# The second attention's residual added in PSUM, copies per half, and idle products moved

## What was changed

The two halves get PSUM banks of their own. The transposed contexts are signalled per half; ScalarE copies the first and VectorE the second. TensorE multiplies h by the identity into the half's bank and adds the product with w_o there. VectorE's statistics and normalisation read that bank, and a copy of both banks into h follows the statistics. The transpose, the copy with weight and bias, and the gate's products go per half. Idle products: 2 ahead of the last tokens and 2 behind them, 8 instead of 12 behind the product with w_o, 2 instead of none behind the second transpose. Three waits now stand ahead of the last two context steps. The declaration of the new semaphore s_cT_dve is left out.

```diff
@@ -317,8 +317,10 @@
 
         TILE_BANKS, MAX_BANK, CTX_BANK = (4, 5), 7, 6
 
+        CTXT_BANKS, H_BANKS, HT_BANKS, IDLE_BANK = (0, 2), (1, 3), (7, 5), 4
+
         FETCH_PAD = 72
-        WARM = (5, 0, 6, 0, 3, 2, 7, 0, 6, 12, 0, 2, 1)
+        WARM = (5, 0, 6, 0, 3, 2, 7, 0, 6, 8, 2, 2, 1, 2)
 
         def turns_of(g):
 
@@ -914,28 +916,31 @@
                 context(g, 0)
                 tile(p, 3)
                 context(g, 1)
+            pe.wait_ge(d_weights, 6 * 16)
+            pe.wait_ge(s_hbase, 1)
+            pe.wait_ge(s_max, MH)
             context(UNITS - 1, 2)
             context(UNITS - 1, 3)
+            warm(WARM[13], IDLE_BANK)
             to_tokens(UNITS - 1)
+            warm(WARM[13], IDLE_BANK)
             pe.wait_ge(s_norm, UNITS)
             for q in range(NQ):
-                mm = nc.tensor.transpose(ps[:, 0, q * P:(q + 1) * P], ctx_t[:, q, :], ident[:])
-            mm.then_inc(s_cT_ps, 1)
-            pe.wait_ge(s_cT, 1)
-            pe.wait_ge(d_weights, 6 * 16)
+                nc.tensor.transpose(ps[:, CTXT_BANKS[q], 0:P], ctx_t[:, q, :], ident[:]).then_inc(s_cT_ps, 1)
             for q in range(NQ):
-                mm = nc.tensor.matmul(ps[:, 1, q * P:(q + 1) * P], ctxT[:, q * P:(q + 1) * P], w_o[:], start=True, stop=True)
-            mm.then_inc(s_att, 1)
-            warm(WARM[9], 3)
+                pe.wait_ge(s_cT_dve if q else s_cT, 1)
+                nc.tensor.matmul(ps[:, H_BANKS[q], 0:P], ident[:], h[:, q, :], start=True, stop=False)
+                nc.tensor.matmul(ps[:, H_BANKS[q], 0:P], ctxT[:, q * P:(q + 1) * P], w_o[:], start=False,
+                                 stop=True).then_inc(s_att, 1)
+            warm(WARM[9], IDLE_BANK)
 
 
             for q in range(NQ):
                 pe.wait_ge(s_hn, q + 1)
-                mm = nc.tensor.transpose(ps[:, 7, q * P:(q + 1) * P], hn[:, q, :], ident[:])
-            mm.then_inc(s_hT_ps, 1)
-            warm(WARM[10], 3)
-            pe.wait_ge(s_hT, 1)
+                nc.tensor.transpose(ps[:, HT_BANKS[q], 0:P], hn[:, q, :], ident[:]).then_inc(s_hT_ps, 1)
+            warm(WARM[10], IDLE_BANK)
             for q in range(NQ):
+                pe.wait_ge(s_hT, q + 1)
                 mm = nc.tensor.matmul(ps[:, 6, q * N_EXP:(q + 1) * N_EXP], hT[:, q * P:(q + 1) * P], l("w_gate"),
                                       start=True, stop=True)
             mm.then_inc(s_gate, 1)
@@ -1180,12 +1185,14 @@
                     if p == 0 and k == 3:
                         copy_keys1(3)
             act.wait_ge(s_cT_ps, 1)
-            nc.scalar.activation(ctxT[:], ps[:, 0, 0:OWN], ACT.Copy).then_inc(s_cT, 1)
+            nc.scalar.activation(ctxT[:, 0:P], ps[:, CTXT_BANKS[0], 0:P], ACT.Copy).then_inc(s_cT, 1)
 
             act.wait_ge(s_var3, 1)
             inverse_root(rstd3[:], moments3[:, :, 1], 3, eps[:], 1.0, s_std3)
-            act.wait_ge(s_hT_ps, 1)
-            nc.scalar.activation(hT[:], ps[:, 7, 0:OWN], ACT.Identity, scale=l("ln2_w"), bias=l("ln2_b")).then_inc(s_hT, 1)
+            for q in range(NQ):
+                act.wait_ge(s_hT_ps, q + 1)
+                nc.scalar.activation(hT[:, q * P:(q + 1) * P], ps[:, HT_BANKS[q], 0:P], ACT.Identity, scale=l("ln2_w"),
+                                     bias=l("ln2_b")).then_inc(s_hT, 1)
             act.wait_ge(s_gmax, 1)
             nc.scalar.activation(prob[:], prob[:], ACT.Exp).then_inc(s_gexp, 1)
             for x in range(N_EXP):
@@ -1521,19 +1528,19 @@
                 maximum(2 * (p + 2) + 1)
             copy_context(UNITS - 1)
             normalise(UNITS - 1)
-            dve.wait_ge(s_att, 1)
-            dve.wait_ge(s_hbase, 1)
-            nc.vector.tensor_tensor(h[:], ps[:, 1, 0:OWN].rearrange("p (q e) -> p q e", q=NQ), h[:], ALU.add).then_inc(s_h, 1)
-            dve.wait_ge(s_h, 1)
+            dve.wait_ge(s_cT_ps, NQ)
+            nc.vector.tensor_copy(ctxT[:, P:OWN], ps[:, CTXT_BANKS[1], 0:P]).then_inc(s_cT_dve, 1)
             for q in range(NQ):
-                ins = nc.vector.bn_stats(stats3[:, q, :], h[:, q, :])
+                dve.wait_ge(s_att, q + 1)
+                ins = nc.vector.bn_stats(stats3[:, q, :], ps[:, H_BANKS[q], 0:P])
             then(ins)
             for q in range(NQ):
                 ins = nc.vector.bn_aggr(moments3[:, q, :], stats3[:, q, :])
             ins.then_inc(s_var3, 1)
+            nc.vector.tensor_copy(h[:], ps[:, H_BANKS[0]:H_BANKS[1] + 1:2, 0:P]).then_inc(s_h, 1)
             dve.wait_ge(s_std3, 1)
             for q in range(NQ):
-                nc.vector.tensor_scalar(hn[:, q, :], h[:, q, :], moments3[:, q, 0:1], rstd3[:, q:q + 1], ALU.subtract,
+                nc.vector.tensor_scalar(hn[:, q, :], ps[:, H_BANKS[q], 0:P], moments3[:, q, 0:1], rstd3[:, q:q + 1], ALU.subtract,
                                         ALU.mult).then_inc(s_hn, 1)
 
 
```

More of the change, by code:

```diff
@@ L236, in two_layers @@
         s_keys1_ps, s_keys1, s_queries1_ps, s_queries1 = sems("s_keys1_ps s_keys1 s_queries1_ps s_queries1")
-        (s_pass1, s_max, s_split, s_maxT, s_maxrow, s_tile, s_prob2, s_ctx_ps, s_ctx, s_tok, s_norm, s_cT_ps, s_cT, s_att,
+        (s_pass1, s_max, s_split, s_maxT, s_maxrow, s_tile, s_prob2, s_ctx_ps, s_ctx, s_tok, s_norm, s_cT_ps, s_cT, s_cT_dve, s_att,
          s_hbase, s_h) = sems(
-            """s_pass1 s_max s_split s_maxT s_maxrow s_tile s_prob2 s_ctx_ps s_ctx s_tok s_norm s_cT_ps s_cT s_att
+            """s_pass1 s_max s_split s_maxT s_maxrow s_tile s_prob2 s_ctx_ps s_ctx s_tok s_norm s_cT_ps s_cT s_cT_dve s_att
             s_hbase s_h""")
```

## The program it belongs to

```python
h = x + attention(layer_norm(x, ln1_w, ln1_b), w_qkv, b_qkv, w_o, b_o)
return h + moe_ff(layer_norm(h, ln2_w, ln2_b), w_gate, w1, b1, w2, b2)
# attention ends in   ctx @ w_o + b_o
# moe_ff: softmax gate over 8 experts, the best 2 kept, gelu(t @ w1[e] + b1[e]) @ w2[e] + b2[e]
```

## Baseline

| | before |
|---|---|
| median of the timed runs | 153.67 us |
| the profiled execution | 153.84 us |
| span of its slowest core (core 4) | 151.9 us |
| span of core 3, the shortest | 150.1 us |
| spans of cores 0, 1, 2, 5, 6, 7 | 150.8, 151.2, 150.3, 151.0, 150.8, 151.5 us |
| TensorE busy, core 4 | 120.9 us (80%) |
| ScalarE, VectorE busy | 82.9 us (55%), 84.4 us (56%) |
| granted TensorE clock from 113 to 114 us, core 3 | 1.00 |
| the same, core 4 | 0.50 |

### Its profile

The page is one execution under the profiler, slowest core; times in us unless marked ns, Lnnn a source line. Parts: engine busy times, 40 slices in busy tenths (PEclk is TensorE's granted clock), DMA queues, the critical chain, the costliest instruction groups (busy, mean ns, idle before and its releaser), DMA issues.

```text
span 151.9 us, 4548 instructions; the slowest of 8 cores (150.1 to 151.9 us)
## 1 busy us (share of the span) xinstructions
PE 120.9 (80%) x1604; PEld 81.3 (54%) x1614; DVE 84.4 (56%) x223; ACT 82.9 (55%) x171; POOL 43.9 (29%) x76
## 2 busy tenths in 40 slices
PE   5957676968088379798998999998767989999970
PEld 5526662728065346364653344433233879999970
DVE  1489787981547861727693677772131465333353
ACT  3066697781333671254578877789312654555551
POOL 7200247667990029197112111210010000000000
PEclk9999999999857755999999999999987999999997
DMA  3942930345100002003149910000000000000001
GB/s 105 227 136 41 365 153 2 39 58 162 28 4 4 4 2 63 0 0 107 53 141 290 311 50 0 4 0 0 0 6 0 0 0 4 2 0 0 0 2 35
DMA packets 8703, 9.11 MB, mean 60 GB/s; under 512 B 4618, under 2 KB 7306, under 8 KB 8170
## 3 DMA queue, kind: packets, MB, share of 16 engines
q1 hardware_dynamic: 8538, 8.71, 19.7%
q10 hardware_dynamic: 144, 0.13, 0.3%
HBM read 7.85 MB, written 0.98 MB: 58 GB/s over the span
## 4 chain that ended last, share of the span: by engine, by line
PE 58%; ACT 16%; issue 13%; DVE 10%; DVEq 1%; ACTq 0%
PE ps L965 8%; PE ps L950 8%; PE ps L800 5%; PE ps L537 5%; PE ps L785 5%; PE ps L758 4%; PE ps L668 4%; PE ps L844 2%; ACT M L1029 2%; PE ps L570 2%; PE ps L707 2%; ACT probs L1172 2%; ACT M L1020 1%; PE ps L683 1%; PE ps L542 1%
## 5 line engine op out<-in xcount | busy, mean ns | idle before, releaser
L1489 DVE TENSOR_REDUCE neg_max<-ps 128x2 f32<-128x1024 f32 x16 | 19.2, 1222 | 7.3 <-PE ps L758 6.6
L1172 ACT ACTIVATE probs<-ps 128x512 f32<-128x512 f32 x32 | 18.5, 596 | 4.0 <-PE ps L785 3.0
L1198 ACT ACTIVATE Z<-ps,late_sb 128x256 f32<-128x256 f32 x32 | 13.1, 475 | 10.9 <-PE ps L950 10.7
L965 PEld LDWEIGHTS ps<-w_sb,Z 128*128 128x128 f32 x128 | 15.3, 192 | 1.2 <-issue 0.9
L965 PE MATMUL ps<-w_sb,Z 128*128 128x128 f32 x128 | 15.5, 276 | 0.5 <-ACT Z L1198 0.5
L950 PE MATMUL ps<-M,w_sb 128*128 128x256 f32 x64 | 15.1, 381 | 0.0
L537 PE MATMUL ps<-idle 128*128 128x512 bf16 x37 | 13.6, 514 | 1.7 <-issue 1.6
L1585 DVE SCALAR_TENSOR_TENSOR sq<-ps,weight,sq 128x128 f32<-128x128 f32 x16 | 5.5, 350 | 13.2 <-PE ps L965 13.2
L785 PE MATMUL ps<-Qs,states 128*128 128x256 bf16 x64 | 11.8, 274 | 0.9 <-ACT Qs L1160 0.3
L950 PEld LDWEIGHTS ps<-M,w_sb 128*128 128x128 f32 x64 | 11.6, 191 | 1.3
L800 PE MATMUL ps<-probs,Qblk 128*32 128x256 f32 x128 | 10.0, 390 | 0.0
(11 more groups left out here) (218 smaller groups left out, 234.5 us busy)
## 6 DMA issues: line engine op xcount, KB each, us to landing
w_sb<-w SPq DMA_DIRECT2D x4, 1024.0 KB, 8.6
states<-k_scratch SPq DMA_DIRECT2D x2, 288.0 KB
Z<-b SPq DMA_DIRECT2D x1, 512.0 KB, 5.2
k_scratch<-U SPq DMA_DIRECT2D x3, 128.0 KB
Qs<-q_scratch SPq DMA_DIRECT2D x2, 144.0 KB
late_sb<-late SPq DMA_DIRECT2D x1, 283.0 KB, 5.0
xT_sb<-xT SPq DMA_DIRECT2D x1, 256.0 KB, 3.2
x<-x_rows SPq DMA_DIRECT2D x1, 256.0 KB, 4.1
```

The source lines that it names most:

```text
L965: mm = nc.tensor.matmul(ps[:, down_banks(x)[q], 0:P], hidden[:, x % 2, f, q * P:(q + 1) * P], w2[:, x, f, :], start=f == 0, stop=f == FF_B ...
L1172: nc.scalar.activation(probs[:, g % 2, k, j:j + 2, :].rearrange("p j t -> p (j t)"), ps[:, TILE_BANKS[k % 2], :], ACT.Exp).then_inc(s_prob ...
L1198: nc.scalar.activation(hidden[:, x % 2, f, :], ps[:, bank, c:c + OWN], ACT.Gelu_apprx_tanh, bias=late[:, n:n + 1]).then_inc(s_gelu, 1)
L1489: nc.vector.tensor_reduce(neg_max[:, p % 2, j * NQ:(j + 1) * NQ], ps[:, 2 * (u % 2):2 * (u % 2) + 2, :], AX, ALU.max, negate=True).then_in ...
```

## Timing with the edit

The edit saved 0.91% of the run time.

The kernel after took 152.02 us, the median of 4 runs (151.82 to 152.26), against 153.70 us for the kernel before in its 4 runs (153.19 to 154.28). The ratio is 0.9909, with a 95% interval of 0.9887 to 0.993: faster by 0.9%. Here and in the experiments disturbed runs are left out of the ratios, but not of the medians and ranges. The profiled execution took 151.9 us, and its longest span is core 2's, 149.7 us; before, these were 153.84 and 151.9 us. In what follows each core of a run's one profiled execution is measured over "the stage": from the start of VectorE's last context copy to the first product of the experts. On core 4 of the kernel before it ran from 108.83 to 118.16 us.

What follows compares the result with a forecast made beforehand. It took a chain of waits over TensorE, ScalarE and VectorE, then experts keeping TensorE busy, as the bound. 153.67 us less 0.9 for the rearranged work and about 0.8 for the idle products gave 152.0 us, range 151.1 to 153.1.

Steps and rivals of the forecast that it cites:

- The stage is on the path of every core: Between last attention context and experts: one chain of waits over three engines, whose savings arrive at the end almost whole.
- The work other than the clock: From the last attention context to the experts: rearranged chain and per-half operand save about 0.9 us on every core.
- The step up to the normalisation: From the contexts' copy to the normalised rows: rows should come about 0.6 to 0.7 us earlier.
- The experts' operand per half: Ahead of the experts: operand transposed, copied and used per half, from two banks, about 0.3 us less.
- the split copy: Copy of the contexts (0.38 us) split over two engines, about 0.1 us less.
- the addition and its hop: Addition of 0.42 us leaves the chain with its hop of about 0.1, since the sum forms in PSUM.
- the products that bring in the residual: Two products more per half on TensorE, whose first half hides little: about 0.3 us added.
- The copy into h: Copy that Pool needs, ahead of the experts: falls in VectorE's wait for the root.
- Idle products ahead: Idle products ahead of the tokens and of the transposes fall into waits, at most 0.1 us lost.
- The clock: Fall of TensorE's clock after attention expected gone or later on most cores, worth 0.3 to 1.1 us.
- the idle products' overrun: Idle products behind the attention output hold TensorE past the ready rows, costing the slowest core about 1.1 us.
- The strongest way to the other side: Fewer idle products let the clock halve in the first experts, ending at about 154.5 us; chance of slower 0.05.

## Looking back

### Why the prediction was right, and where its terms were off

The forecast was 152.0 us with faster as the likely side; 152.02 us was measured. Here "the stage" is the time from the start of VectorE's last copy of a context to the first product of the experts, "behind" is behind the product with w_o, and a ratio is a time over that of the kernel before. The clocks and stages are those of one profiled execution of each kernel.

The main cause: in the kernel before, TensorE's granted clock fell to 0.50 on six of eight cores between 110 and 113 us, where TensorE has gaps of up to 0.8 us behind the last attention context, and the 12 idle products meant to keep it up then took 3.8 to 4.4 us instead of 2.75 and held the engine past the rows it was to transpose. With nothing but four idle products added ahead, in waits of 0.8 us, the clock was 1.00 on all cores, that stage took 8.2 instead of 9.2 to 9.3 us, and the ratio was 0.9957. With the rearrangement alone and the old idle products the ratio was 0.999; the whole change with 12 idle products behind had 0.9922, and as it is, with 8, 0.9909. The two products behind the second transpose play no part: without them the ratio was 0.9914 and the clock 1.00. The whole change without the four ahead had 0.9968, and its clock fell on seven cores: the rearranged work does not keep the clock up.

- **The stage is on the path of every core.** The forecast said that what it saves reaches the end almost whole. So it did: from the first expert product to the last statistics the slowest cores took 30.49 us before and 30.48 after.
- **The work other than the clock, forecast 0.9 us.** It measures 0.84 us at the same clock: a stage of 8.23 us on core 3 before, 7.39 after. The forecast counted this on every core, whatever the idle products. In fact the rearrangement gives 0.55 with 12 of them behind (7.68), and the cut to 8 the other 0.29. The step up to the normalisation, forecast 0.6 to 0.7, measured 0.65 to its start (5.92 to 5.27 us into the stage) and 0.52 to its end. The difference is a cost that the forecast left out: two halves normalised out of PSUM take 0.73 us, out of SBUF they took 0.60. The Trainium skill, "VectorE: DVE Perf Modes", section "The TRN2 errata — SBUF-src ops pay a fixed extra latency per instruction", lists a fixed part of 120 cycles for a read of PSUM against 58 for SBUF; at 0.96 GHz that would be about 0.065 us each, an estimate from that page, and the rows agree, with 0.13 us for two. The experts' operand per half, forecast 0.3, gave 0.32 with 8 products behind; with 12 it gave 0.03, since the transposes waited for the idle products.
- **Its parts do not add up to its 0.6 to 0.7.** They were 0.1 for the split copy and 0.5 for the addition and its hop, less 0.3 for the products that bring in the residual: 0.3 us. With that figure the whole forecast would have been about 152.3 us. The step came out right because two parts were mis-sized, both to the cautious side. The product chain starts 0.31 us earlier (2.59 instead of 2.90 us into the stage) and not 0.1: the copy starts 0.11 earlier, as it no longer waits for the second half's transpose, it is 0.10 shorter, and its last 0.1 lies between its end and the product, where the rows do not say why. The products for the residual were to cost 0.3; from the start of the products to the end of the statistics it is 1.54 us after and 1.88 before, so that with 0.42 us of addition and its hop of 0.1 gone they cost about 0.2, the statistics' reads of PSUM included. The copy into h was to hide in VectorE's wait for the root, and did: it took 0.39 us, and VectorE still waited 0.48 behind it.
- **Idle products ahead, forecast at most 0.1 lost.** The second transposes start 1.77 us into the stage, against 1.76 or 1.77 before: nothing.
- **The clock, forecast 0.3 to 1.1 us and about 0.8 in the sum.** It is worth 0.95 to 1.1 us on each core where it fell. The forecast took "gone or later on most cores"; it was gone on all eight. It priced the fall by the idle products' overrun alone, which is right for the core it read. It left out that the products with w_o also slow down: on three cores of the kernel before the normalisation started 0.5 us late, hidden behind the overrun. In the whole change without the four ahead, late rows were 0.9 of the 1.0 us lost on four of the seven cores.
- **The sum.** 0.84 and 1.1 make 1.94 us on a core whose clock had fallen, where the forecast had 1.7; the medians differ by 1.68. The profiled executions differ by 1.94. The execution is longer than its longest span by 1.94 us before and by 2.2 after; why that part grew was not tested. So the direction and the two mechanisms were foreseen, but that the forecast came within 0.02 us is luck: it had 0.2 to 0.3 too little in the stage, and the runs gave about as much less at the end.
- **The strongest way to the other side, about 154.5 us by a fall in the first experts.** It did not come with the whole change, but it is real: with the old arrangement and only the block behind cut to 8, one core's clock fell there, 16 products took 6.56 instead of 3.70 us, and its span was 2.6 us longer than that of a core that kept the clock; the kernel took 154.36 us, no faster than before. With the whole change less the four ahead the clock fell in the stage and was back before the experts. Whether the four ahead alone would guard the old arrangement with 8 behind was not run.

The parts of the change don't simply add up, though the forecast summed them so. The rearrangement is worth about nothing in the stage while the clock falls and 12 products stand behind (9.19 to 9.35 us on those cores, against 9.18 to 9.34 before), and 0.55 us once it does not fall. Cutting the block from 12 to 8 is worth 0.29 us of the stage with the rest of the change in place (7.68 to 7.39). Alone it shortens the stage on cores whose clock has fallen (8.38 to 8.73 us), and it let the clock of another fall later, in the experts.

### What to carry to other kernels

Look in the trace for where the granted clock falls, and put idle work that is to keep it up into the waits ahead of that place. A block that stands only behind it comes too late: here it took 1.4 to 1.6 times as long once the clock had fallen, and became the wait itself. Look whether the instruction after such a block has a wait in its row; if it has none, the block may be too long, and making its inputs ready earlier then buys little. Read the clock and the stage on every core, since the slowest sets the time, and judge a cut of idle work by the worst core of a run.

### What the runs showed of the hardware

The fall is not the same from core to core in one execution of the same program: in the kernel before, cores 2 and 3 kept 1.00 and the others fell between 110 and 113 us; with the rearrangement alone it was cores 4 to 6 that kept it. TensorE was not idle in the stretch ahead of the fall, nor was it less busy than on a core that kept its clock: core 4 of the kernel before, which fell, was busy for 1.04 of the 2 us from 108 us and 0.67 of the 2 us from 110; core 3, which did not, for 0.45 and 1.27. With nothing but the four idle products more, core 4 was busy for 1.26 and 1.46, and kept its clock, as all eight cores did. What decides between two cores with the same work stays open. And the cost of a fall depends on where it comes and what stands there. In the old arrangement it was 0.2 to 0.5 us of the stage with 8 idle products behind and 0.95 to 1.1 with 12; in the rearranged one 1.0 to 1.1 with 8 and 1.5 to 1.7 with 12; in the experts it was 2.6 us.
